# A gated two-direction scan block: column scan before row scan, and the column copy one period ahead

## What was changed

The scans change places: the column scan runs in steps 0 to 5, the row scan in steps 6 to 11. The copy to column order is made by ScalarE in twelve pieces in steps 7 to 11 of the period before the scan, each as soon as VectorE has read that part of `u_col` for the last time. The column sums (with the skip term) gather in `hs` and `u_col`; `hs` holds the row scan's first half later, so the column sums join the rows in one transposing read of `u_col` (add 2). In the last step of a period both convolution planes and both SiLU come early. VectorE's program, and the second half of TensorE's periods, are written out without a loop.

```diff
 # run_steps(pe, ...), step of TensorE
                     if conv:
                         conv_plane(n, 1 - par, s, e, 0)
+                    if conv and s == PER_UNIT - 1:
+                        conv_plane(n, 1 - par, s, e, 1)
                     if gate:
                         project(ps_g, xt_g, D, g_proj)
-                    if conv:
+                    if conv and s < PER_UNIT - 1:
                         conv_plane(n, 1 - par, s, e, 1)
...
-                run_steps(pe, 1, static and n < -1, step)
+                run_steps(pe, 1, True, step)
 # ScalarE
+            EARLY = {8: (1,), 9: (3,), 10: (6, 7), 11: (9, 10)}
+            LATE = {7: (0,), 8: (2,), 9: (4, 5), 10: (8,), 11: (11,)}
+            def copy_rows(n, j, c, scanning):
+                act.wait_ge(silu_done, plane_taken(2 * ((n + 1) * PER_UNIT + c) + 1))
+                if scanning:
+                    act.wait_ge(u_col_read, n * PER_UNIT + (2 * min(c, PER_UNIT - 1 - c) + (1 if c < HALF else 2)))
+                act.activation(u_col[:, :, c * CR:(c + 1) * CR].rearrange("p w r -> p r w"),
+                               slot[j][:, c * CR:(c + 1) * CR, :], ACT.Copy).then_inc(ucol_ready, 1)
...
-                    if scan and s < HALF:
-                        pair = slice(HALF - 1 - s, HALF + 1 + s, 2 * s + 1)
-                        act.activation(u_col[...][:, pair, :, :], slot[par][...][:, pair, :, :],
-                                       ACT.Copy).then_inc(ucol_ready, 1)
+                    if conv:
+                        for c in EARLY.get(s, ()):
+                            copy_rows(n, 1 - par, c, scan)
+                    if conv and s == PER_UNIT - 1:
+                        silu(n, 1 - par, s, 0)
+                        silu(n, 1 - par, s, 1)
... (gate: tanh; then norms, x_out)
+                    if conv:
+                        for c in LATE.get(s, ()):
+                            copy_rows(n, 1 - par, c, scan)
 # VectorE, add(n, par, q, c)
+                cv, hv, rv = ucf[:, lo:lo + CH], hs[:, lo:lo + CH], slotf[par][:, lo:lo + CH]
                 if q == 0:
-                    dve.scalar_tensor_tensor(out=hv, in0=uv, scalar=del_c, in1=hv, op0=mult, op1=add)
+                    dve.scalar_tensor_tensor(out=hv, in0=cv, scalar=del_c, in1=hv, op0=mult, op1=add)
                 elif q == 1:
-                    dve.tensor_tensor(uv, uv, hv, ALU.add).then_inc(rows_added, 1)
+                    dve.tensor_tensor(cv, cv, hv, ALU.add).then_inc(cols_added, 1)
+                elif q == 2:
+                    rows = hv.rearrange("p (h w) -> p h w", w=WW)
+                    turned = u_col[:, :, c * CR:(c + 1) * CR].rearrange("p w h -> p h w")
+                    dve.tensor_tensor(rows, rows, turned, ALU.add).then_inc(u_col_read, 1)
                 else:
-                    src = hs[:, lo:lo + CH].rearrange("p (w h) -> p h w", h=HH) if q == 2 else \
-                        u_col[:, c * CR:(c + 1) * CR, :].rearrange("p w h -> p h w")
-                    dst = slot[par][:, 0:HH, c * CR:(c + 1) * CR]
-                    dve.tensor_tensor(dst, dst, src, ALU.add).then_inc(cols_added, 1)
+                    dve.tensor_tensor(rv, rv, hv, ALU.add).then_inc(rows_added, 1)
 # VectorE, first scan of a period
-                            dve.wait_ge(silu_done, plane_taken(2 * (n * PER_UNIT + PER_UNIT) - 1))
+                            dve.wait_ge(ucol_ready, (n + 1) * PER_UNIT)
...
-            run_periods(dve, period, IMAGES)
+            run_periods(dve, period, IMAGES, loop=False)
```

More of the change, by code:

```diff
@@ L235, in conv_seq_kernel @@
         d_added = sem("d_added")
+        cols_added = sem("cols_added")
+        u_col_read = sem("u_col_read")
         rows_added = sem("rows_added")
-        cols_added = sem("cols_added")
         s_ready = sem("s_ready")
@@ L264, in wait_alone @@
             eng.wait_ge(s, value)
-            eng.sem_inc(passed, 1)
+            if not isinstance(value, int):
+                eng.sem_inc(passed, 1)
         def x_job(n, s):
@@ L682, in silu @@
                 ins.then_inc(silu_done, 1)
+            EARLY = {8: (1,), 9: (3,), 10: (6, 7), 11: (9, 10)}
[5 more added lines that the diff above has]
+                act.activation(u_col[:, :, c * CR:(c + 1) * CR].rearrange("p w r -> p r w"),
+                               slot[j][:, c * CR:(c + 1) * CR, :],
+                               ACT.Copy).then_inc(ucol_ready, 1)
             def store_out(g, r):
@@ L714, in step @@
                         ins.then_inc(x_evac, 1)
-                    if scan and fixed and s == 0:
-                        silu(n - 1, par, PER_UNIT - 1, 1)
-                    if conv and not (fixed and s == 0):
+                    if conv and s > 0:
                         silu(n, 1 - par, s - 1, 1)
-                    if scan and s < HALF:
[L721 to L724, removed]
-                        pair = slice(HALF - 1 - s, HALF + 1 + s, 2 * s + 1)
-                        act.activation(u_col[:, :, :].rearrange("p w (c r) -> p c r w", r=CR)[:, pair, :, :],
-                                       slot[par][:, :, :].rearrange("p (c r) w -> p c r w", r=CR)[:, pair, :, :],
-                                       ACT.Copy).then_inc(ucol_ready, 1)
+                    if conv:
[4 more added lines that the diff above has]
+                        silu(n, 1 - par, s, 1)
                     if gate:
@@ L1001, in add @@
             def add(n, par, q, c):
-                u = slotf[par]
                 lo = c * CH
-                uv, hv = u[:, lo:lo + CH], hs[:, lo:lo + CH]
+                cv, hv, rv = ucf[:, lo:lo + CH], hs[:, lo:lo + CH], slotf[par][:, lo:lo + CH]
                 if q == 0:
-                    dve.scalar_tensor_tensor(out=hv, in0=uv, scalar=del_c[:, par:par + 1], in1=hv,
+                    dve.scalar_tensor_tensor(out=hv, in0=cv, scalar=del_c[:, par:par + 1], in1=hv,
                                              op0=ALU.mult, op1=ALU.add).then_inc(d_added, 1)
                 elif q == 1:
-                    dve.tensor_tensor(uv, uv, hv, ALU.add).then_inc(rows_added, 1)
-                else:
-                    src = hs[:, lo:lo + CH].rearrange("p (w h) -> p h w", h=HH) if q == 2 else \
-                        u_col[:, c * CR:(c + 1) * CR, :].rearrange("p w h -> p h w")
-                    dst = slot[par][:, 0:HH, c * CR:(c + 1) * CR]
-                    dve.tensor_tensor(dst, dst, src, ALU.add).then_inc(cols_added, 1)
+                    dve.tensor_tensor(cv, cv, hv, ALU.add).then_inc(cols_added, 1)
[3 more added lines that the diff above has]
+                    dve.tensor_tensor(rows, rows, turned, ALU.add).then_inc(u_col_read, 1)
+                else:
+                    dve.tensor_tensor(rv, rv, hv, ALU.add).then_inc(rows_added, 1)
             def settle_states(n):
@@ L1052, in pair_scans @@
                     phase, c = q // 2, HALF * (q % 2) + 2 * (s % STEPS) + k
-                    src = slotf[par] if phase == 0 else ucf
+                    src = ucf if phase == 0 else slotf[par]
                     if c == HALF and q == 1:
@@ L1065, in pair_scans @@
                         add(n, par, 1, 0)
-                        dve.wait_ge(rows_added, (n + 1) * PER_UNIT)
-                    if phase == 0 and c >= HALF:
-                        dve.wait_ge(ucol_ready, n * HALF + (c - HALF + 1))
+                        dve.wait_ge(cols_added, (n + 1) * PER_UNIT)
                     forward(n, src, phase, c)
@@ L1080, in pair_adds @@
                     if q == 3 and c == HALF + 1:
-                        dve.wait_ge(cols_added, n * (2 * PER_UNIT) + PER_UNIT)
+                        dve.wait_ge(u_col_read, (n + 1) * PER_UNIT)
                     pr = n * (2 * PER_UNIT) + (PER_UNIT * phase + c)
@@ L1126, in period @@
                     add(n, par, 3, 0)
-                    dve.wait_ge(cols_added, (n + 1) * (2 * PER_UNIT))
+                    dve.wait_ge(rows_added, (n + 1) * PER_UNIT)
                     dve.memset(state[:, :], 0.0).then_inc(s_ready, 1)
```

## The program it belongs to

```python
h = layernorm(x) * ln_g + ln_b
x_in, gate = split(h @ w_in + b_in, 2);  gate = sigmoid(gate)
u = silu(depthwise_conv3x3(x_in, conv_w) + conv_b)

def scan(s):                         # along the sequence, per channel
    r = cumsum(s * ssm_b / a_pow)    # a_pow = max(a ** t, 1e-20)
    return r * a_pow * ssm_c + s * ssm_d
def bid(s): return 0.5 * (scan(s) + flip(scan(flip(s))))

y_row = bid(u in row order);  y_col = bid(u in column order), turned back
out = x + (0.5 * (y_row + y_col) * gate) @ w_out + b_out
```

## Baseline

| | before |
|---|---|
| median of three runs | 3248.75 us (3245.78 to 3252.51) |
| profiled execution, its own time | 3251.56 us |
| its span | 3249.8 us |
| granted TensorE clock, mean | 0.963 |
| busy: TensorE / VectorE / ScalarE / GpSimd | 87% / 88% / 58% / 41% |
| DMA, mean rate | 235 GB/s |
| ScalarE's copy to column order (L726) | 96 of 2930 ns, 1536 elements a partition each |
| chain that ended last: VectorE / TensorE / issue | 33% / 31% / 20% |

### Its profile

One profiled execution on the slowest core, in us unless ns is written; L12 is line 12 of the kernel. 1 busy time (PEld: TensorE's weight loads), 2 busy tenths in 40 slices (PEclk: granted clock), 3 DMA queues, 4 the chain that ended last, 5 costly groups with the idle time before them and its releaser, 6 DMA issues.

```text
span 3249.8 us, 55001 instructions
## 1 busy us (share of the span) xinstructions
PE 2824.1 (87%) x17480; PEld 1642.5 (51%) x17480; DVE 2851.2 (88%) x3224; ACT 1895.9 (58%) x3186; POOL 1343.6 (41%) x1157
## 2 busy tenths in 40 slices
PE   4688676799989999999989999999989988876599
PEld 2344232455555555555545555555555544444377
DVE  4515999999999999999999999999999999999923
ACT  4666453666657575666657575666657553534254
POOL 3323556456472647454363647455463401000100
PEclk8899888899999999999999999999999999998899
DMA  7777687898979798898979798898979797965431
GB/s 245 257 195 201 183 229 198 251 261 255 275 235 290 218 305 234 268 260 254 276 228 295 225 302 231 271 254 256 275 232 297 217 282 194 270 171 165 152 138 66
DMA packets 420299, 764.66 MB, mean 235 GB/s; under 512 B 42048, under 2 KB 282176, under 8 KB 420032
## 3 DMA queue, kind: packets, MB, share of 16 engines
q1 hardware_dynamic: 395840, 695.55, 74.9%
q10 hardware_dynamic: 24192, 66.07, 5.1%
HBM read 521.62 MB, written 239.86 MB: 234 GB/s over the span
## 4 chain that ended last, share of the span: by engine, by line
DVE 33%; PE 31%; issue 20%; DMA 5%; POOL 5%; ACT 3%; SPq 1%; DVEq 0%; ACTq 0%; POOLq 0%
DVE slot L1018 11%; PE ps_o L572 8%; PE ps_c L560 7%; PE ps_x L539 6%; PE ps_g L539 5%; DVE u_col L979 5%; DVE hs L979 4%; DVE hs L998 3%; DVE u_col L998 2%; DVE bst L956 2%; DVE sg L1046 2%; DMA xg<-in_x_dram 2%; PE ps_x L533 2%; POOL ln_x L826 2%; DMA xa<-in_x_dram 1%
## 5 line engine op out<-in xcount | busy, mean ns | idle before, releaser
L560 PE MATMUL ps_c<-cb,wc 128*32 128x380 f32 (+1 forms) x9216 | 839.6, 500 | 10.2 <-ACT slot L680 9.6
L821 POOL TENSOR_SCALAR lt<-mv 128x3 f32<-128x3 f32 x192 | 309.9, 1614 | 1195.7 <-DVE mv L961 1140.3
L539 PE MATMUL ps_x<-xt_x,w_in_sb 128*128 128x384 f32 x1536 | 567.5, 514 | 56.9 <-ACT xt_x L712 56.9
L572 PE MATMUL ps_o<-w_out_sb,sg 128*128 128x256 f32 x2016 | 562.8, 412 | 0.0
L539 PE MATMUL ps_g<-xt_g,w_in_sb 128*128 128x384 f32 x1440 | 511.5, 498 | 17.2 <-ACT xt_g L705 15.9
L560 PEld LDWEIGHTS ps_c<-cb,wc 128*32 128x32 f32 x9216 | 266.4, 112 | 462.1 <-issue 437.2
L572 PEld LDWEIGHTS ps_o<-w_out_sb,sg 128*128 128x128 f32 x2016 | 445.2, 260 | 64.5 <-issue 21.2
L539 PEld LDWEIGHTS ps_x<-xt_x,w_in_sb 128*128 128x128 f32 x1536 | 285.3, 196 | 329.4 <-issue 121.4
L705 ACT ACTIVATE xt_g<-ps_g,cols 128x384 f32<-128x384 f32 x336 | 207.5, 668 | 391.3 <-PE ps_g L533 391.0
L659 ACT ACTIVATE xa<-xa,ln_x 128x256 f32<-128x256 f32 x540 | 284.6, 596 | 233.3 <-POOL ln_ring L831 233.3
L659 ACT ACTIVATE xn_g<-xg,ln_gt 128x256 f32<-128x256 f32 x507 | 267.7, 591 | 228.3 <-DMA xg<-in_x_dram 218.1
(11 more groups left out here) (107 smaller groups left out, 4010.1 us busy)
## 6 DMA issues: line engine op xcount, KB each, us to landing
tab<-ratio_scratch SPq DMA_DIRECT2D x386, 384.0 KB, 4.3
cb<-xin_scratch SPq DMA_DIRECT2D x768, 192.0 KB, 5.1
xin_scratch<-xs SPq DMA_DIRECT2D x192, 384.0 KB, 5.1
xa<-in_x_dram SPq DMA_DIRECT2D x182, 384.0 KB, 4.6
xg<-in_x_dram SPq DMA_DIRECT2D x181, 384.0 KB, 5.2
scan_scratch<-slot SPq DMA_DIRECT2D x84, 768.0 KB, 8.0
sg<-scan_scratch SPq DMA_DIRECT2D x168, 384.0 KB, 4.4
out_dram<-xg ACTq DMA_DIRECT2D x168, 384.0 KB, 4.8
```

Source lines behind the costliest of these rows:

```text
L539: ins = pe.matmul(ps_t[:, j, 0:JOB], w_in_sb[:, k, first + j * P:first + (j + 1) * P], src[:, k, :], start=(k == 0), stop=(k == KH - 1))
L560: ins = pe.matmul(acc[b][WIDE * g:WIDE * (g + 1), :, lo:hi], wc[:, j, g, dw + 1, b, :], cb[e][:, g, :, lo + dw:hi + dw], start=(dw == 0), ...
L572: ins = pe.matmul(o, parts[k].rearrange("c (p i) -> c i p", i=TILES)[:, t, :], w_out_sb[:, k, :], start=False, stop=(k == KH - 1))
L821: pool.tensor_scalar(lt[:, 0, :], mv[:, :, 1], 1.0, LN_EPS, ALU.mult, ALU.add).then_inc(ln_step, 1)
```

## Timing with the edit

New time over old: 0.9693, so faster.

| | before | after |
|---|---|---|
| median | 3248.95 us (4 runs) | 3150.05 us (4 runs, 3149.23 to 3154.11) |
| ratio after / before | | 0.9693, 95% interval 0.9676 to 0.971 |
| span of the profiled execution | 3249.8 us | 3148.0 us |
| mean period over 15 periods | 176.0 us | 169.1 us |

The change took 99 us off. First the page after: part 1 (busy time, share of the span, instructions), and TensorE and VectorE from part 2 (busy tenths in 40 slices).

A forecast was written before the change was run, and what follows sets the result against it. VectorE sets the 176.0 us period; once relieved, TensorE stands in the way at 169 us. With the period put at 171.5 us, 4.5 us less, 16 times, is 72 us: 3177 us, from 3130 to 3235.

The forecast's parts named there:

- the relief of VectorE: VectorE, each period: 6.8 us less add work and about 2 us less waiting; VectorE alone would come to about 167 us.
- The prediction's price: VectorE's adds: 12 of 24 transposing adds a period become contiguous, 1511 to 944 ns each, 6.8 us less work.
- about 2 us for it: VectorE's mid-period wait for the column copy goes, since u is copied a period ahead: about 2 us a period.
- TensorE's floor: TensorE's steps, 14.09 us apart where it leads the chain of waits, stand in the way at 169 us a period.
- The full ScalarE: Steps 7 to 11: twelve copies of about 1.5 us join some 10 us of other work; three fullest steps near 14.5 us.
- Loops as nothing: VectorE's program written out without its loop: counted as no effect either way.
- The way to end slower: Last copy behind last SiLU holds back first scan: 8 us a period, ending near 3265 us; chance of slower overall 0.12.

## Review

### Why the prediction was right, and which step of it missed

It forecast 3177 us, 72 us less, in a range of 3130 to 3235; measured were 3150.05 us, 99 us less. The direction and the main cause were right. That the time fell into the range is in part luck, as two errors went opposite ways: the relief of VectorE was put at 8.8 us a period, more than the 6.9 us that reached a full one, and then cut to 4.5 us by a floor held against the wrong mean.

**The main cause.** The change makes twelve of 24 transposing adds of a period contiguous, 1511 to 945 ns each, and this is most of the gain. The kernel before with only these adds made contiguous (which leaves out the turn of their sums to row order) took 3173.4 us against 3250.7, 77 us less; the kernel after with only their old price put back took 3235.2 us, 85 us more. The prediction's price of 12 x 0.57 = 6.8 us a period is what VectorE's adds lost. That the mean period lost nearly the same, 176.0 to 169.1 us, is chance: the adds alone brought 77 us, some 5 us a period over fifteen, and the rest came from elsewhere. On the price, the Trainium skill says in SBUF — State Buffer, section "Door 1: The DMA port swizzle", that SBUF has 16-byte lines and an access that goes to a new line each time pays; the trace agrees, with 384 bytes from element to element at 1507 ns and contiguous rows at 945 ns.

**The rest: one wait of 2.9 us a period, for the last copy to column order.** The prediction counted about 2 us for it among VectorE's savings; that it counts was right, but not how. It falls in step 5, which TensorE paces at 14.1 us, so it lengthens no step there. What it takes is VectorE's lead: VectorE comes late into the transposing steps, which are longer than TensorE's 14.1 us, and the first two of them stretch by about 2 us together. With flat adds and an early last SiLU the kernel before took 3172.7 us; with the last copy moved from step 5 to the end of step 4 besides, 3148.9 us, as fast as the whole change, and VectorE's gate product in step 6 started 1.2 us after its tanh instead of 3.2 us. The new order of the scans and the copy a period ahead are one way to get there, not the only one. The copy wasn't moved alone, without the early SiLU.

**The step that missed: TensorE's floor.** The prediction set the mean period of 176.0 us against twelve TensorE steps of 14.09 us, 169 us, and so cut the gain to 4.5 us a period. But 176.0 us is a mean of full periods (182.0 us) and of light ones with part of the work (155 to 163 us), and the floor holds for the full ones only. These stood 13 us above it, and at 175.1 us still stand 6 us above. So it did not stop the gain at 4.5: a full period lost 6.9 us and a light one at the end 6.8, in fifteen periods (the first, counted too in the prediction, gained nothing). The floor works step by step: steps 10 and 11, which hold eight of the twelve changed adds, went from 33.7 to 28.2 us together in the mean of the full periods, twice TensorE's 14.1. VectorE was relieved of 10.6 us a period, 6.8 us of adds and 3.8 us of waits for ScalarE's copy and last SiLU, and waits some 4 us more ahead of the gate product (5.6 us in all before, 60.4 after, from 400 to 2700 us). With the other twelve adds made contiguous too, which leaves the column sums out, a full period lost only 1.8 us more where a light one lost 7.3, and the kernel took 3093.0 us. The Trainium skill, Perfetto Trace Analysis, section "Optimization Strategy", says that a kernel can have several regimes whose most-contended engine differs; this trace agrees: after the change seven of twelve steps of a full period (1 to 7) are TensorE's at 14.1 us, and the steps after them wait for VectorE, whose transposing adds lie in steps 6 to 8.

**What it left out: the first step of a period.** It was 16.6 us long before and is 17.1 us long after in the mean of the full periods. That is 3.0 us above TensorE's 14.1, about half of what now stands above its pace. TensorE waits there for ScalarE's norm of the gate's input, which waits for a load from DRAM: 8.7 us in all before and 18.1 after, from 600 to 2600 us. No run changed that load.

**The full ScalarE.** The prediction put the three fullest steps near 14.5 us, for the twelve copies that fall on ScalarE on top of some 10 us of other work a step. Steps 8 to 11 after the change are 14.7, 16.1, 16.1 and 12.2 us long in the mean of the full periods (the early convolution of the last step moves time between the last two), and the sum is 2.7 us above TensorE's pace. But ScalarE is not what stretches them: its other work was 8.3 to 8.5 us in steps 7 to 10 of the period read before the change, with the copies it was busy 13.5 us in each of the two fullest, and from 600 to 2600 us TensorE waited 0.9 us for ScalarE's input to the gate's projection and 32.6 us for VectorE's gate product.

**Loops as nothing.** Right: with VectorE's loop and most of TensorE's put back the kernel took 3148.2 us.

**The way to end slower** was that the last copy holds back the first scan. It did not come about: VectorE waited 0.2 us in 14 periods there. Its price did not follow from the forecast either: 8 us more on 171.5 us a period come to some 3305 us, not 3265.

### What to carry to other kernels

Split the periods by kind before holding a mean against a floor: an engine's floor taken from one kind says nothing of the others. A wait inside a stretch that another engine paces need not be free if the waiting engine is the slow one in the next stretch: move the wait, and see whether the next stretch shortens. And an order of work that lets a turned result be read once, with all else contiguous, can pay through the price of the adds alone: 77 of the 99 us here.

### What the runs showed of the hardware

The price of these transposing adds does not add up over their operands. Before, two of three operands went in runs of eight elements and the third in steps of 384 bytes: 1511 ns. After, only the third goes in such steps: 1507 ns. One stepping operand costs the full 0.56 us over 768 elements, against 945 ns with all three contiguous.

A wait that disappears need not give time. With the last SiLU early, the 55.1 us that VectorE had waited for it in 14 periods turned into other waits: VectorE's ahead of the gate product grew from 1.5 to 37.1 us, TensorE's for ScalarE's norm behind a load from DRAM from 3.9 to 17.3 us. The median moved from 3173.4 to 3172.7 us.

After a standstill TensorE was slower for a while. In the first step of the full period read after the change it stood 3.25 us for that norm. Its granted clock was 0.50 (1.2 GHz) for the 2.7 us that followed, and six transposes took 1.54 us instead of 0.82; that step was 5.0 us longer than TensorE's pace.
